# Cross-attention with a routed expert FFN on one core: rebuilt head, reordered scatters, earlier last router steps

**Trace summary.** How to read it: one execution, slowest core, us unless ns; L and a number is a source line. 1 busy time by engine, 2 the same in 40 slices (tenths; PEclk the granted TensorE clock), 3 DMA queues, 4 the chain that set the end, 5 groups by cost and what they waited for, 6 DMA issues and landing times.

```text
span 402.1 us, 6927 instructions
## 1 busy us (share of the span) xinstructions
PE 337.1 (84%) x1873; PEld 159.3 (40%) x1873; DVE 268.8 (67%) x719; ACT 224.4 (56%) x491; POOL 206.3 (51%) x356
## 2 busy tenths in 40 slices
PE   2248719799999979979997998999975989999994
PEld 1021202233333423332432432333313766667794
DVE  6808707677978948866885887888363756655463
ACT  2117106566787757757676676676863544445331
POOL 6556522271646765675576571260660366545554
PEclk9999957999999989998999999999996999999998
DMA  4975299905434534355164154100221322221163
GB/s 127 241 211 147 84 336 407 354 28 133 133 117 109 145 89 148 71 156 160 37 181 123 45 143 123 39 27 4 70 83 47 82 66 58 72 73 42 39 185 104
DMA packets 40723, 48.67 MB, mean 121 GB/s; under 512 B 4636, under 2 KB 30364, under 8 KB 40684
## 3 DMA queue, kind: packets, MB, share of 16 engines
q1 hardware_dynamic: 34748, 34.59, 31.9%
q10 hardware_dynamic: 3920, 9.44, 6.2%
q0 software_dynamic: 2016, 4.16, 3.1%
HBM read 24.42 MB, written 23.56 MB: 119 GB/s over the span
## 4 chain that ended last, share of the span: by engine, by line
PE 59%; POOL 12%; issue 11%; DVE 7%; DMA 6%; SPq 2%; ACT 1%; DVEq 0%; POOLq 0%
PE ps_s L748 12%; PE ps_pv L783 11%; PE ps_t L763 10%; PE ps_s L979 6%; POOL x_slots L588 4%; DVE nmax L1272 4%; PE ps_pv L1001 3%; PE ps_b L719 2%; DMA qst<-nrow 2%; PE ps_s L1034 1%; PE ps_t L1034 1%; DMA qst<-q_stack 1%; PE ps_a L791 1%; POOL nsp L520 1%; PE ps_b L723 1%
## 5 line engine op out<-in xcount | busy, mean ns | idle before, releaser
L1272 DVE TENSOR_REDUCE nmax<-ps_s 128x1 f32<-128x512 f32 x256 | 168.2, 685 | 71.3 <-PE ps_s L748 68.6
L1117 ACT ACTIVATE probs<-ps_t 128x512 f32<-128x512 f32 x256 | 142.0, 600 | 58.3 <-PE ps_t L763 57.9
L748 PE MATMUL ps_s<-kst,qst 96*128 96x512 bf16 x256 | 104.4, 411 | 8.6 <-DMA qst<-q_stack 5.0
L763 PE MATMUL ps_t<-qst,kst 102*128 102x512 bf16 x256 | 98.5, 392 | 12.3 <-issue 9.3
L783 PE MATMUL ps_pv<-probs,vx 128*32 128x512 f32 x512 | 68.7, 609 | 1.7 <-ACT probs L1117 1.5
L683 POOL DMA_INDIRECT y_pairs<-probs,desty x35 | 33.9, 970 | 42.5 <-DVE probs L1495 41.2
L763 PEld LDWEIGHTS ps_t<-qst,kst 102*128 102x128 bf16 x256 | 25.5, 101 | 75.0 <-ACT probs L1117 47.6
L748 PEld LDWEIGHTS ps_s<-kst,qst 96*128 96x128 bf16 x256 | 25.4, 100 | 57.0 <-DVE nmax L1272 41.9
L588 POOL DMA_INDIRECT x_slots<-pay,posi x28 | 27.8, 994 | 12.4 <-issue 6.4
L1490 DVE SCALAR_TENSOR_TENSOR probs<-probs,xb,ps_s 128x256 f32<-128x256 f32 x35 | 16.8, 480 | 22.2 <-ACT probs L1211 22.2
L520 POOL TENSOR_TENSOR nsp<-nmax,zero 128x16 bf16<-128x16 f32 x16 | 3.4, 213 | 53.5 <-DVE nmax L1272 38.4
(11 more groups left out here) (197 smaller groups left out, 529.8 us busy)
## 6 DMA issues: line engine op xcount, KB each, us to landing
x_slots<-blank ACTq DMA_DIRECT2D x4, 2080.0 KB, 20.0
kst<-k_stack SPq DMA_DIRECT2D x16, 384.0 KB, 4.2
qst<-q_stack SPq DMA_DIRECT2D x16, 384.0 KB, 5.4
k_stack<-ks SPq DMA_DIRECT2D x8, 384.0 KB
xb<-x_slots SPq DMA_DIRECT2D x35, 65.0 KB, 1.8
ctx_sb<-in_ctx_t SPq DMA_DIRECT2D x8, 256.0 KB, 2.9
k_stack<-ks SPq DMA_DIRECT2D x8, 256.0 KB
wst<-in_w SPq DMA_DIRECT2D x8, 256.0 KB, 3.5
```

What stands on the lines that cost most here:

```text
L748: ins = pe.matmul(ps_s[s % NS][:, :], qst[par][0:ROWS, e, p, t * P:(t + 1) * P], kst[par][0:ROWS, p, :], start=True, stop=not masked)
L763: ins = pe.matmul(bank[:, :].rearrange("k (e q) -> k e q", e=2), kst[par][0:KROWS, p, ks_], qst[par][0:KROWS, :, p, :], start=True, stop=n ...
L1117: act.activation(probs[c % NPR][:, :], ps_t[bank_of(c)[0]][:, :], ACT.Exp, scale=SCALE).then_inc(s_exp, 1)
L1272: dve.tensor_reduce(nmax[:, g, 2 * t + e, j:j + 1], ps_s[s % NS][:, :], AX.X, ALU.max, negate=True).then_inc(s_max, 1)
```

**Timings so far.**

| | before |
|---|---|
| time, median of 3 runs (lowest to highest) | 406.45 us (406.4 to 407.13) |
| profiled execution: time, span in the profile | 403.89 us, 402.1 us |
| TensorE matmul busy | 337.1 us (84%) |
| VectorE, ScalarE, GpSimd busy | 268.8, 224.4, 206.3 us |
| mean granted TensorE clock | 0.962 |
| one mask conversion on ScalarE (L1079, 128x1024), one row maximum on VectorE (L1272) | 1.05 us, 0.685 us |
| from 50 to 59 us: TensorE busy, granted clock, share of the DMA engines busy | 0.56 us, 0.56, 0.99 |
| blanking of the expert slots (ScalarE's queue, at the loop's start): 4 DMAs of 2,080 KB | 20.0 us to landing |

**Computes.**

```python
def reference(x, ctx, mask, Wq, bq, Wk, bk, Wv, bv, Wo, bo, router_w, w1, w3, w2):
    # x (8, 256, 128), ctx (8, 512, 128), mask (8, 256, 512) of bools
    n = layernorm(x)
    q, k, v = heads(n @ Wq.T + bq), heads(ctx @ Wk.T + bk), heads(ctx @ Wv.T + bv)
    scores = where(mask, q @ k.T / sqrt(8), -1e9)
    x = x + merge(softmax(scores) @ v) @ Wo.T + bo
    n = layernorm(x)
    top_vals, top_idx = top_k(n @ router_w, 2)      # 8 experts
    combine = scatter(softmax(top_vals), top_idx)
    h = silu(n @ w1[e]) * (n @ w3[e])               # F = 256, for every expert e
    return x + sum_e(combine[e] * (h @ w2[e]))
```

**Patch.**

- The mask is loaded whole in one DMA, and one flag is formed from it by eight TensorE matmuls on the raw bytes (read as bf16, times a column of 2^100), where ScalarE's conversions gave the sums before. TensorE branches once, ahead of the first 24 tiles, and tiles and loop lie in the same branch. Of the mask conversions on ScalarE four stay early, four come after the third sequence's key copy, at the end of its head.
- The first key projection no longer waits for the query. The first parts of K and Q are written by ScalarE out of PSUM, the others by VectorE out of PSUM, and the stores to device memory are spread over two queues, each part stored as it is ready. The first stack is loaded pair by pair, and the first four tiles wait for the first pair alone.
- The V projection, the bias row and the residual's preparation move from ahead of the first tiles to among and behind them.
- In the loop, GpSimd's scatters of sequence i-2 come behind the splitting of the maxima of i+1. In the last body they come first.
- In the last body, the steps of the router and the ranks come up to seven chunks earlier.
- In the blocks, the number of the expert is read a block ahead, the destinations are formed on GpSimd instead of VectorE, and there are eight output buffers instead of four.

```diff
 # TensorE
+            def mask_sum():
+                pe.wait_ge(s_big, 1)
+                pe.wait_ge(s_mask, 16)
+                for n in range(B):
+                    ins = pe.matmul(ps_pv[0:1, :], big[:, :], mask_sb[:, n].bitcast(BF16), start=(n == 0), stop=(n == B - 1))
+                ins.then_inc(s_mf, 1)
...
             def head():
+                pe.wait_ge(s_wk, 16)
+                k_proj(0, 0)
                 pe.wait_ge(s_idz, 6)
-                xn_turn(0)
-                pe.wait_ge(s_w, 16 * 4)
-                q_proj(0)
-                k_proj(0, 0)
+                xn_turn(0, ps_a)
+                pe.wait_ge(s_wq, 16 * 2)
+                q_proj(0, ps_t[0])
+                mask_sum()
                 pe.wait_ge(s_kf, 1)
-                pe.wait_ge(s_ones, 1)
-                mask_sum(0, 1, ps_b)
-                pe.wait_ge(s_vo, 16 * 5)
-                pe.wait_ge(s_flag, 1)
-                v_proj(0, 0)
...
                 xn_turn(1)
                 q_proj(1)
+                k_proj(1, 1)
...
+            def first_tiles(masked):
+                if masked:
+                    pe.wait_ge(s_mb, 1)
+                for s in range(LEAD):
+                    tile(0, s, 0, masked)
+                    if s == 15:
+                        pe.wait_ge(s_kf, 2)
+                        pe.wait_ge(s_vo, 16 * 5)
+                        v_proj(0, 0)
+                    if s == 17:
+                        turn_max(0, 0, ps_a)
...
-                either(pe.value_load(flag[0:1, 0:1]), first_tiles)
-                pe.wait_ge(s_nrow, 1)
-                mask_sum(0, B, ps_a)
-                pe.wait_ge(s_flag, 2)
...
             def attention(masked):
 
+                first_tiles(masked)
...
             head()
-            either(pe.value_load(flag[0:1, 1:2]), attention)
+            pe.wait_ge(s_flag, 1)
+            either(pe.value_load(flag[0:1, 0:1], min_val=0, max_val=1), attention)
...
             def up(b):
-                experts[b] = pe.value_load(experti[0:1, b:b + 1], min_val=0, max_val=E - 1)
...
                 ins.then_inc(s_up, 1)
+                if b + 1 < NB:
+                    load_expert(b + 1)
 # ScalarE
             def head():
...
+                act.dma_start(wk_sb[:, :], wk_t).then_inc(s_wk, 16)
+                act.dma_start(ctx_sb[0][:, :], ctx_t[0]).then_inc(s_ctx[0], 16)
+                act.dma_start(bk_sb[:, :], bk.rearrange("(p o) -> p o", o=1)).then_inc(s_kpart, 16)
+                act.dma_start(mask_sb[:, :], mask_v).then_inc(s_mask, 16)
...
+                act.activation(ks[:, 0, :], ps_b[:, :], ACT.Identity, bias=bk_sb[:, :]).then_inc(s_kh, 1)
+                xnT_copy(0, ps_a)
...
+                act.activation(qs[:, 2, :], ps_t[0][:, 0:S], ACT.Identity, bias=bq_sb[:, :]).then_inc(s_split, 1)
...
                 k_copy(1, 1)
-                for n in range(1, B):
+                for n in range(4):
                     mask_bias(n)
...
                 k_copy(2, 0)
+                for n in range(4, B):
+                    mask_bias(n)
 # SyncE
             def head():
...
+                for k, (t, a, cnt) in enumerate(reversed(TERMS[1])):
+                    sp.wait_ge(s_split, k + 1)
+                    sp.dma_start(qd[0, t:t + cnt, 0].rearrange("t d p n -> (d p) t n"),
+                                 qs[0:64, a:a + cnt, :]).then_inc(s_dram, 16)
+                sp.wait_ge(s_zrow, 32)
+                sp.wait_ge(s_dram, 16 * 9)
+
+                for j in range(J):
+                    sp.dma_start(kst[0][0:ROWS, j, :], kd[:, :, j].rearrange("t r n -> (t r) n")).then_inc(s_fst if j == 0 else s_stk[0], 16)
+                    sp.dma_start(qst[0][0:ROWS, :, j, :],
+                                 qd[:, :, :, :, j].rearrange("s t e d n -> (t e d) s n")).then_inc(s_fst if j == 0 else s_stk[0], 16)
+                stack(0, 1, 0)
...
-                to_dram(0)
-                stack(0, 0, 0)
-                stack(0, 1, 0)
                 next_ctx(2, 0)
 # GpSimd, loop
+                if not early(i, 7):
+                    scatter(i - 2)
                 if early(i, 6):
                     split(i + 2, par, second)
...
-                if later(i, 2):
-                    scatter(i - 2)
                 if later(i):
                     choose(i - 1)
                 if early(i, 7):
                     max_parts(i + 1, 0)
                 if later(i):
                     weights(i - 1)
+                if later(i, 2) and early(i, 7):
+                    scatter(i - 2)
 # GpSimd, blocks
+            def place(b):
+                pool.wait_ge(s_xb[b % NXB], 16 * (b // NXB + 1))
...
+                pool.tensor_scalar(desty[:, b % NYB:b % NYB + 1], xb[:, b % NXB, D + 1:D + 2], valid[:, b:b + 1], dump[:, b:b + 1],
+                                   ALU.mult, ALU.add).then_inc(s_idx, 1)
...
+            place(0)
             for b in range(NB):
+                if b + 1 < NB:
+                    place(b + 1)
                 scatter_block(b)
 # steps of the last body
-                  router=19, xn_turn=22, turn_raw0=22, q_proj=23, turn_max0=26, k_proj=27, rank=(30, 25))
+                  router=19, rank=30, xn_turn=22, turn_raw0=22, q_proj=23, turn_max0=26, k_proj=27)
+        PE7 = dict(PE, turn_xn2=12, router=14, rank=19)
+        ACTE7 = dict(ACTE, xt2=12, gap=17)
-                   logits=19, route=(20, 21, 22), normalise0=23, positions=(0, 1, 2), last=26)
+                   logits=19, route=(20, 21, 22), normalise0=23, positions=(0, 1, 2))
+        DVE7 = dict(DVE, moments2=(8, 8, 8), logits=14, route=(14, 14, 14), last=19)
```

More of the change, by code:

```diff
@@ L65, in xattn_ffn_kernel @@
     SCALE = float(DH) ** -0.5
+    BIG = 2.0 ** 100
+    ALL_ONES = BIG * 2.0 ** -125 * (1.0 + 1.0 / 128) * P * B
     MASKED = 1.0e9 * float(DH) ** 0.5
@@ L97, in xattn_ffn_kernel @@
         mbias = sb("mbias", [P, B, QT, S2], BF16)
-        msum = sb("msum", [P, B], F32)
-        total = sb("total", [1, 2], F32)
-        flag = sb("flag", [1, 2], I32)
+        big = sb("big", [P, 1], BF16)
+        total = sb("total", [1, 1], F32)
+        flag = sb("flag", [1, 1], I32)
         wq_sb = sb("wq_sb", [P, D], F32)
@@ L199, in xattn_ffn_kernel @@
         ht = [probs[2][:, F * n:F * n + F] for n in range(2)]
-        yb = [probs[3][:, D * n:D * n + D] for n in range(NYB)]
+        yb = [probs[3 + 4 * (n // 4)][:, D * (n % 4):D * (n % 4) + D] for n in range(NYB)]
         dsg = [probs[4][:, S * n:S * n + S] for n in range(2)]
@@ L217, in xattn_ffn_kernel @@
         ps_b = pb("ps_b", [P, 512], F32)
-        s_x = sem("s_x"); s_w = sem("s_w"); s_vo = sem("s_vo")
+        s_x = [sem(f"s_x{n}") for n in range(3)]; s_wq = sem("s_wq"); s_wk = sem("s_wk"); s_vo = sem("s_vo")
         s_wf = [sem("s_wf0"), sem("s_wf1")]
         s_w2 = sem("s_w2")
-        s_ctx = [sem("s_ctx0"), sem("s_ctx1")]; s_mask = sem("s_mask"); s_masks = sem("s_masks")
+        s_ctx = [sem("s_ctx0"), sem("s_ctx1")]; s_mask = sem("s_mask"); s_big = sem("s_big")
         s_zero = sem("s_zero"); s_const = sem("s_const"); s_idz = sem("s_idz"); s_ones = sem("s_ones")
@@ L371, in to_dram @@
                     for g in range(G):
-                        sp.wait_ge(s_stk[g], 2 * 16 * n)
+                        sp.wait_ge(s_stk[g], stacked(n - 1, g))
                 sp.wait_ge(s_split, 6 * n + 3)
@@ L620, in head @@
                 pool.iota(laney[:, :], pattern=[[1, E]], base=0, channel_multiplier=0).then_inc(s_idz, 1)
+                pool.memset(big[:, :], BIG).then_inc(s_big, 1)
                 norm(0, 0)
                 pool.wait_ge(s_xn, 1)
[L623 to L626, removed]
+                pool.memset(kst[0][ROWS:P, :, :].bitcast(U32), ONES2).then_inc(s_const, 1)
+                pool.wait_ge(s_const, 1)
                 norm(0, 1)
@@ L629, in head @@
                 split(1, 1, lambda: None)
+                pool.wait_ge(s_split, 12)
+                pool.memset(kst[1][ROWS:P, :, :].bitcast(U32), ONES2).then_inc(s_const, 1)
+                pool.wait_ge(s_const, 2)
+                pool.memset(blank[:, :, :], 0.0).then_inc(s_blank, 1)
+                max_parts(0, 0)
                 pool.wait_ge(s_ob, 1)
-                pool.wait_ge(s_x, 32)
+                for n in range(3):
+                    pool.wait_ge(s_x[n], 16)
                 pool.tensor_tensor(res[:, :, :], x_sb[:, :, :],
@@ L705, in _, with xn_turn, q_proj @@
         def _(pe):
-            def xn_turn(n):
+            def xn_turn(n, bank=ps_b):
                 pe.wait_ge(s_xn, n + 1)
                 for t in range(QT):
-                    ins = pe.transpose(ps_b[:, t * P:(t + 1) * P], xn[:, t, :], ident[:, :])
+                    ins = pe.transpose(bank[:, t * P:(t + 1) * P], xn[:, t, :], ident[:, :])
                 ins.then_inc(s_xnp, 1)
-            def q_proj(n):
+            def q_proj(n, bank=ps_b):
                 pe.wait_ge(s_xnT, n + 1)
```

(130 more changed lines are left out.)

167 lines of the change are left out of this document (69 added, 98 removed).

**Predicted.** TensorE bounds loop and blocks, a chain of projections, splits, stores and reloads the head, GpSimd's scatters the passage. Gains of 11 - 1 + 5 + 4 + 2 = 21 us lead from 406.45 to about 385.5 us, range 376 to 396.

**Outcome.** Faster: a run takes 6.5% less time than it did.

| | before | after |
|---|---|---|
| time, median (lowest to highest) | 406.42 us (404.21 to 407.13) | 380.12 us (378.55 to 387.09) |
| ratio, 95% interval | | 0.9348 (0.9293 to 0.9404) |
| profiled execution: span | 402.1 us | 377.8 us |
| TensorE matmul busy | 337.1 us (84%) | 328.4 us (87%) |
| mean granted TensorE clock | 0.962 | 0.949 |

The 387.09 us is a disturbed execution, which the ratio leaves out. The kernel is 26 us faster by the medians (24.3 us between the two profiled executions); forecast was 21. The sum came near, but its terms did not, as the two traces show when they are cut at the same events: the first exponential of each sequence, the first matmul of the blocks, the first matmul of the dense experts.

What follows compares the result with a forecast made beforehand.

Steps and rivals of the forecast that it cites:

- Loop: Sequence loop: with the scatters behind the split, 5 us gained of TensorE's 8.4 us waiting on GpSimd for turned maxima.
- Head: Before the first chunk: second branch removed, first tile at about 24 us, first chunk at about 47 us; 11 us gained.
- the blanking: Blanking of expert slots, said to have run alone beside the branch, now meets the loop's first loads; 1 us given back.
- The second branch: After the head's tiles: it holds TensorE for another 8.41 us before the first chunk; the change takes it away.
- Passage: From loop to blocks: scatters of sequence 6 six chunks earlier gain about 4 us; the rest of the chain stays.
- Blocks: Expert blocks: reading the expert ahead and freeing VectorE of destinations gains perhaps 0.05 us a block, 2 us in all.
- GpSimd as the blocks' pace: Blocks: GpSimd's destinations and scatters set 2.6 us a block instead of 1.9, costing 24 us; chance of slower overall 0.05.

**Why the total was right and its terms were not.**

The main cause of the measured outcome is the order of GpSimd's work in the loop. In the kernel before, four scatters of about 1.25 us each stood ahead of the splitting of the next sequence's row maxima, and TensorE, which takes its work in order, stood still for up to 2.8 us per sequence until it could turn them. With the scatters behind the split, sequences 2, 3 and 4 fell from 33.4, 33.3 and 31.6 us to 29.1, 29.6 and 29.3 us, TensorE being busy in all but 0.2 to 0.6 us of each. It was shown from both sides: the changed kernel with only this order undone took 393.65 us instead of 380.12, the old kernel with only this order done took 393.44 us instead of 405.68. As ratios to the old kernel that is 15 us from the one side and 11 from the other, of 26. The traces put 9 to 10.4 us of it into sequences 2 to 4; in the changed kernel with the old order some 3.5 us more stand in sequence 7, whose granted clock fell to 0.50 for 6 us, and that is not shown to be the order's. The second cause is the blocks, with 8.1 us.

- **Loop, forecast 5 us, measured 11 (10.4 in sequences 2 to 4).** The mechanism was right, its size was halved for caution, "as other waits will show". No other wait showed: the loop is bound by TensorE at 28.9 of 29.1 us. And TensorE's waits for the split, 8.4 us in the old kernel's loop, were not the whole price. In sequences 2 and 3 the old kernel's granted clock was 0.95 against 1.00 after, and TensorE was busy for 30.5 us in each instead of 28.9: behind a wait of 2.75 us the next score matmuls took 0.61 to 0.63 us instead of 0.38. That fall does not follow every wait: in the changed kernel with the old order a wait of 2.77 us left the clock at 1.00, and sequence 2 took 32.0 us, while sequence 3, at 0.95, took 33.3.
- **Head, forecast 11 us less 1 us for the blanking, measured 1.0, and 2.8 in the first sequence.** This step failed. The forecast had the first tile at 24 us (measured 24.6) and the tiles' end near 44 (42.4), both good, and then started the first chunk at 47 us behind ScalarE's mask conversions. These ended at 46.6 us, but the chunk waited for something that the forecast had left out, the turned maxima in SyncE's queue. It started at 57.5 us, since the blanking of the slots, 8.3 MB in four DMAs that ScalarE issues just there, ran beside the last stores of keys and the load of the turned maxima on SyncE's queue: 6.2 and 8.0 us for what took 2.1 and 2.9 us once the blanking was issued later. In the kernel before the same blanking had run beside a branch that held TensorE anyway. The forecast had it run alone there, which it did not (from 48 to 59 us the DMA engines moved 1.8 MB of it and 1.5 MB of stack loads), and gave it 1 us; it held the first chunk for 8.8. With the blanking issued later the first chunk came at 48.7 us, but the first sequence grew from 28.9 to 34.5 us, so the blanking was paid among the loop's loads instead; a thinner spread was not run.
  The other part of the wait is the order in SyncE's queue: the maxima were copied at 38.7 us and issued at 49.5, behind the stores of keys and the wait for their landing, and even with the blanking later they were issued at 45.8. With the blanking later in both kernels, the first chunk comes at 48.7 us in the changed one and at 55.9 in the old: 7.2 us are what the new head is worth without the collision, of the 11 forecast.
  The Trainium skill, "DMA: Bandwidth & Descriptors", section "Issuing engines are not separate DMA queues", says that DMAs issued by different engines run on the same 16 DMA engines and interleave. The trace agrees: blanking from ScalarE's queue delayed SyncE's stores from 2.1 to 6.2 us.
- **The second branch, 8.41 us in the chain, 9.3 in the view of waits.** That the wait at it would be gone was right; that the head would keep the gain was not, as the wait for the maxima took its place. With the blanking moved away in the old kernel that wait was still 6.9 us instead of 9.3, so the blanking added about 2.4 us. The changed kernel's one branch shows 3.9 us of such time ahead of the first tile. In all three traces a 16 KB transfer of instructions ends 1.5 to 1.6 us before TensorE goes on, and starts 6.7 us (old kernel), 4.1 us (blanking later) and 1.4 us (changed kernel) into the wait, with the DMA engines busy for 0.95, 0.95 and 0.76 of the time until then.
  The Trainium skill, "Runtime: NRT & Kernel Launch", section "Instruction fetch mechanics", says that a taken branch to a target outside the fetched window forces a DMA fetch before execution goes on. The traces agree, with a stall of 9.3 us beside the blanking and 6.9 us without it and one transfer of instructions in each; that it is TensorE's code is read from its time alone, as the record names no engine.
- **Passage, forecast 4 us, measured 2.7.** The rows of the first block land 16.8 us earlier, most of it inherited; counted from the start of sequence 7, the block's first expert matmul comes 2.7 us earlier. With the earlier steps that sequence itself became longer (25.0 instead of 23.1 us to its last exponential), with 1.2 us of TensorE waiting for the second layer norm on GpSimd and 0.8 for a split behind the scatters that come first there.
- **Blocks, forecast 2 us, measured 8.1.** The gain was given 0.05 us a block. It is 0.23 us a block. Read back into its own block, the number of the expert (a register load of 0.30 us in TensorE's queue, uncovered) cost 4.7 us; the destinations back on VectorE cost 1.8 us in the blocks; the other 1.6 us belong to the two together or to the eight buffers, which were not run apart. With both, TensorE is busy in 28.00 of 28 us: the blocks are at its rate.
- **GpSimd as the blocks' pace, the strongest way to end slower,** did not come: a destination takes it 0.34 us and a scatter 1.02 us, together with gaps about 1.57 us, just under the 1.61 us of an undisturbed block. It is nearly at the limit, and the chain that ends last now runs over GpSimd: scatters, reloads and the final additions, with 1.2 us more from the first dense matmul to the end. That last part was not traced further.

So the total came out near by luck, because the errors offset each other: 6 us too much in the head and the first sequence, 1.3 us too much in the passage and 1.2 at the end, against 6 us too little in the loop and 6 in the blocks.

**What to carry to other kernels.**

Where a busy in-order engine waits for a helper, look at what the helper does just before, and move what nobody waits for behind it; the wait may cost more than itself when the clock falls behind it. A bulk DMA without a deadline must be looked at as a neighbour: when the work beside it changes, ask which short transfer it meets now. A register load in front of a block's first matmul belongs a block ahead, under running matmuls.

**What the runs showed of the hardware.**

A branch held TensorE for 6.9 us without the blanking, 9.3 us beside it and 3.9 us in the changed kernel. A 16 KB transfer of instructions of 1.0 to 1.3 us ended 1.5 to 1.6 us before TensorE went on each time, so that the three prices differ by when it started; what held it back was not settled. Two DMAs of 6 KB took 8.0 us to release the first chunk beside 8.3 MB of blanking, and 2.9 us without. A destination of 128 numbers took GpSimd 0.34 us and VectorE 0.27 us, so moving it cost GpSimd 0.07 us more than it freed on VectorE.
